# A depthwise filter pipeline that runs one step less ahead, with two operations in another order

## The chip, the cores and the metric

The kernel runs on one core of one Trainium2 chip. The metric is device time in microseconds (us), lower is better. Three runs of the kernel before took 2370.55 to 2381.43 us, median 2379.72 us.

A core has four engines that compute, each with its own instruction stream: TensorE (PE; its weight loads are listed as PEld), VectorE (DVE), ScalarE (ACT) and GpSimd (POOL). SyncE (SP) issues the transfers. They meet only at semaphores.

## The reference

Two layers on x of shape (32, 64, 128, 128) in float32, batch by channel by height by width:

```python
x = x + _L0_conv_ref(_gn(x), L0_conv_weights1)   # Hartley transform, 20 x 20 modes mixed over channels, and back
x = x + _L1_conv_ref(_gn(x))                     # Sobel filters across and down, then a square root

def _gn(v, G=32, eps=1e-5):      # two channels to a group
    g = v.reshape(B_, G, C_ // G, H_, W_)
    return ((g - mean(g)) / sqrt(var(g) + eps)).reshape(v.shape)

def _depthwise_sobel(x):         # _L1_conv_ref
    gx = conv(x, [[-1, 0, 1], [-2, 0, 2], [-1, 0, 1]])    # each channel by itself, SAME
    gy = conv(x, [[1, 2, 1], [0, 0, 0], [-1, -2, -1]])
    return sqrt(gx * gx + gy * gy + 1e-8)
```

Only 20 x 20 of the frequencies of a plane are kept, so the first layer adds to each plane of 128 x 128 a product of small matrices: basis (transposed) times coefficients times basis.

## The kernel before

The 2048 planes (batch by channel) lie with the height on the 128 partitions. The kernel has three parts. `pass1` reads x once and gathers the 20 x 20 modes and the sums for the statistics. `mix` multiplies the modes by the weights and works out means and variances. `pass2` reads x again, adds the first layer, filters, and writes the output. The change is in `pass2` alone.

`pass2` goes in 256 steps of 8 planes. Step r of the text is `at(i, r)` in the code; n is used for it below. The buffer `xpad` holds the planes of 8 steps. For the planes of one step the work goes like this:

- TensorE `second_axis` (L989): four products of coefficients and basis into `v_ps`. ScalarE `copy_v` (L1070) copies them to `v_sb`, which has two buffers. TensorE `first_axis` (L1001): two products with the basis into `y_ps`, which has one buffer.
- VectorE `centre` (L1163): x = x + y in `xpad`, once y is there and the load of x has landed.
- POOL `neighbours` (L945): the sum of each pixel and its right neighbour, into `pairs` (two buffers). The sum is then split in two parts for the matmuls: ScalarE `high` (L1064) rounds it to `p_hi`, and POOL `low` (L950) takes the rest, `p_lo` = pairs - p_hi.
- TensorE `across` and `down` (L1009), each in two halves h of four planes: sixteen stencil matmuls in all, four to a half and a direction, into `g_ps`. `across` waits for `low` of its step.
- ScalarE `square_across` (L1077) and `square_down` (L1083), VectorE `add` (L1169), ScalarE `roots` (L1090), VectorE `finish` (L1192): square, add, take the root, and add it with the mean to x. Each comes once per half. `finish` is two instructions a half, and so is `roots`.
- SyncE stores the planes of step n (L916), waits until they are stored, and loads those of step n + 8 in their place (L188).

The order is written out by hand: each engine has a function `step` that says what it does in step n, and waits on semaphores hold the data apart. Before, in step n, TensorE runs `second_axis(n+4)`, `first_axis(n+3)`, `across(n)`, `down(n)`; ScalarE `copy_v(n+4)`, `high(n+1)`, the squares of n, a coefficient operation in 8 of 32 steps (L1101 to L1112), `roots(n)`; VectorE `finish(n-1)`, `centre(n+3)`, `copy_coef` in 11 of 32 steps, `add(n)`; POOL `low(n+1)`, `neighbours(n+3)`. In those 11 steps TensorE also transposes coefficients (L977) between `across` and `down`, for the next pair of tiles (32 steps). The last pair has neither coefficient operations nor transposes. The engines that use `over_steps` run 64 steps to a turn of a hardware loop, with a step before it and 63 behind it written out.

Of the kernel before, what the change touches and what calls it, by code (L numbers as in the profile page):

```python
# [818 lines left out]
def pass2(nc, sb, ps, sem, mat, x_p, out_p, mats, xpad, modes, rows, corner, mscale, x_in):  # L819

    ctx = ExitStack()
    with ctx:
# [63 lines left out]
        def at(i, r):  # L886

            return i * PERIOD + r

        def before(i, r, n):  # L890

            return isinstance(i, int) and at(i, r) < n

        def beyond(i, r):
            return isinstance(i, int) and at(i, r) >= ALL
# [4 lines left out]
        def group(i, r):  # L900

            g = r % PSTEPS - T_STEP
            return g if 0 <= g < TGRP and not beyond(i, r - r % PSTEPS + PSTEPS) else None
# [32 lines left out]
        @block.gpsimd  # L936
        def _(pool):
            for par in range(2):
                nc.gpsimd.memset(coef_t[:, par, :, NB:PITCH], 0.0).then_inc(cleared, 1)
            nc.gpsimd.memset(xpad[:, :, :, 0:W + 2:W + 1], 0.0).then_inc(padded, 1)  # L940

            def neighbours(i, r):
                pool.wait_ge(centred, at(i, r) + 1)
                plane = xpad[:, r % XSTEPS]
                nc.gpsimd.tensor_tensor(pairs[:, r % 2, :, 0:W + 1], plane[:, :, 0:W + 1], plane[:, :, 1:W + 2],  # L945
                                        ALU.add).then_inc(paired, 1)

            def low(i, r):
                pool.wait_ge(hi_ready, at(i, r) + 1)
                nc.gpsimd.tensor_tensor(p_lo[:, r % 2, :, 0:W + 1], pairs[:, r % 2, :, 0:W + 1],  # L950
                                        p_hi[:, r % 2, :, 0:W + 1].bitcast(FP32), ALU.subtract).then_inc(lo_ready, 1)

            def step(i, r):
                if not beyond(i, r + 1):
                    low(i, r + 1)
                if not beyond(i, r + 3):
                    pool.wait_ge(lo_ready, at(i, r) + 2)
                    neighbours(i, r + 3)

            pool.wait_ge(padded, 1)  # L960
            neighbours(0, 0)
            neighbours(0, 1)
            low(0, 0)
            pool.wait_ge(lo_ready, 1)
            neighbours(0, 2)
            over_steps(pool, step)

        @block.tensor
        def _(pe):
            def transposes(i, r, g):  # L970

                t = pair_of(i, r) + 1
                if g == 0:
                    pe.wait_ge(coef_ready, 2 * t + 2)
                pe.wait_ge(v_out, at(i, r) + 5)
                for j in range(4 * g, min(4 * g + 4, NB)):
                    mm = nc.tensor.transpose(t_ps[:, j - 4 * g, :], coef[:, j].rearrange("p q k -> p (q k)"), mat("ident"))  # L977
                mm.then_inc(pe_t, 1)
# [57 lines left out]
            first_axis(0, 0)  # L1036
            second_axis(0, 2)
            first_axis(0, 1)
            second_axis(0, 3)
            first_axis(0, 2)  # L1040

            def step(i, r):
                if not beyond(i, r + 4):
                    second_axis(i, r + 4, group(i, r - 1) if r else None)
                if not beyond(i, r + 3):
                    first_axis(i, r + 3)
                pe.wait_ge(lo_ready, at(i, r) + 1)
                across(i, r, 0)
                across(i, r, 1)
                if group(i, r) is not None:  # L1050
                    transposes(i, r, group(i, r))
                down(i, r, 0)
                down(i, r, 1)
# [5 lines left out]
        def _(act):  # L1059
# [60 lines left out]
                nc.scalar.activation(coef_t[:, 0, :, 4 * g:4 * g + n].rearrange("k p j -> k j p"),  # L1120
                                     tile0_ps[g % len(tile0_ps)][:, 0:n, :], ACT.Copy).then_inc(tile0_act, 1)
            act.wait_ge(setup, 1)
            for u in range(4):
                copy_v(0, u)
            high(0, 0)

            def step(i, r):
                if not beyond(i, r + 4):
                    copy_v(i, r + 4)
                if not beyond(i, r + 1):  # L1130
                    high(i, r + 1)
                square_across(i, r, 0)
                square_across(i, r, 1)
                square_down(i, r, 0)
                square_down(i, r, 1)
                n = r % PSTEPS - COEF_STEP
                if 0 <= n < 8 and not beyond(i, r - r % PSTEPS + PSTEPS):
                    if n == 0:
                        act.wait_ge(pe_t, (pair_of(i, r) + 1) * TGRP)
                    coefficients(pair_of(i, r) + 1, n // 2, n % 2)  # L1140
                    if n == 1:
                        corners(pair_of(i, r) + 1)
                roots(i, r, 0)
                roots(i, r, 1)
# [4 lines left out]
        def _(dve):  # L1149
# [61 lines left out]
            dve.sem_inc(coef_out, TGRP)  # L1211
            centre(0, 0)
            centre(0, 1)
            centre(0, 2)

            def step(i, r):
                if not before(i, r, 1):
                    finish(i, r - 1, 0)
                    finish(i, r - 1, 1)
                if not beyond(i, r + 3):  # L1220
                    centre(i, r + 3)
                if group(i, r) is not None:
                    copy_coef(i, r, group(i, r))
                add(i, r, 0)
                add(i, r, 1)
# [19 lines left out]
```

## Time and profile before

| | |
|---|---|
| median of three runs | 2379.72 us (2370.55 to 2381.43) |
| the profiled execution, its own time | 2381.43 us |
| its span, from the first to the last instruction | 2379.4 us |
| granted TensorE clock, mean of the span | 0.973 |
| PE busy | 2216.2 us, 93% |
| ACT busy | 1984.9 us, 83% |
| DVE busy | 1805.4 us, 76% |
| POOL busy | 1612.6 us, 68% |
| share of 16 DMA engines' time | 61.9% (queue q1) |

The profiled execution took 2.0 us more than its span; that much lies outside the first and last instruction. The shares are means over the three parts. Matmuls are pipelined, so the duration of one (0.4 us) is longer than the distance from one to the next, and the starts are what counts. In the rows of waits, an idle spell of an engine is put down to the operation that ended last among those it waited for; "issue" means that the profile shows nothing that it waited for.

### The profile page before, as it was taken

How to read it: one execution, taken by the hardware profiler on the slowest of the kernel's cores; microseconds unless marked ns; L12 is line 12 of the kernel's file. 1: busy time of each engine (PE TensorE's matmuls, PEld its weight loads, DVE VectorE, ACT ScalarE, POOL GpSimd, SP SyncE). 2: the span in 40 equal slices, each digit the busy share in tenths (PEclk: the TensorE clock that was granted, in tenths of full speed). 3: DMA queues.
4: the chain of work that ended last, by engine and by line, in shares of the span. 5: the costliest groups of instructions: out<-in, count | busy, mean ns of one | idle time of the engine just before them, and what ended most of it. 6: DMA issues, size and time to landing. Idle time of an engine off the chain costs nothing.

```text
span 2379.4 us, 61113 instructions
## 1 busy us (share of the span) xinstructions
PE 2216.2 (93%) x21212; PEld 1625.6 (68%) x21212; DVE 1805.4 (76%) x2714; ACT 1984.9 (83%) x3700; POOL 1612.6 (68%) x916
## 2 busy tenths in 40 slices
PE   5999999999992587999999999999999999999998
PEld 4777777777782575666666666666666666666665
DVE  4888888888867155887887887886787787787777
ACT  5888888888863326999999989988989989989988
POOL 4766666676643025777777777777777777777776
PEclk9999999999996787999999999999999999999999
DMA  7777777777736421666666665666666666666666
GB/s 206 203 200 205 200 198 207 198 201 197 207 95 138 100 56 54 186 182 182 186 178 193 180 187 170 192 178 183 190 178 184 188 178 182 190 177 189 190 189 186
DMA packets 808889, 421.41 MB, mean 177 GB/s; under 512 B 20912, under 2 KB 807344, under 8 KB 807472
## 3 DMA queue, kind: packets, MB, share of 16 engines
q1 hardware_dynamic: 808624, 417.86, 61.9%
q8 instruction: 169, 2.77, 0.5%
q14 instruction: 96, 0.79, 0.1%
HBM read 283.56 MB, written 134.22 MB: 176 GB/s over the span
## 4 chain that ended last, share of the span: by engine, by line
PE 42%; DMA 10%; SPq 4%; issue 3%; ACT 3%; DVE 1%; ACTq 0%; POOLq 0%; POOL 0%; DVEq 0%
PE g_ps L1009 30%; DMA out<-xbuf 9%; PE y_ps L1001 7%; PE v_ps L989 5%; SPq L188 2%; SPq L916 1%; PE v_ps L977 1%; ACT gx L1077 1%; DMA xbuf<-x 1%; DVE g_ps L1169 1%; ACT g_ps L1090 1%; ACT g_ps L1083 1%; ACT p_hi L1064 0%; DVE xbuf L1163 0%; ACT v_sb L1070 0%
## 5 line engine op out<-in xcount | busy, mean ns | idle before, releaser
L1009 PE MATMUL g_ps<-p_hi,stencil 128*128 128x512 f32 x2048 | 852.2, 416 | 6.3 <-DVE xbuf L1192 3.7
L950 POOL TENSOR_TENSOR p_lo<-pairs,p_hi 128x1032 fp32r<-128x1032 f32 x256 | 617.1, 2411 | 309.2 <-ACT p_hi L1064 309.2
L1009 PE MATMUL g_ps<-p_lo,stencil 128*128 128x512 f32 x2048 | 818.1, 399 | 0.0
L1009 PEld LDWEIGHTS g_ps<-p_hi,stencil 128*128 128x128 f32 x2048 | 387.1, 189 | 284.1 <-POOL p_lo L950 135.5
L945 POOL TENSOR_TENSOR pairs<-xbuf 128x1032 f32<-128x1032 f32 x256 | 488.3, 1907 | 53.1 <-POOL p_lo L950 30.3
L1192 DVE SCALAR_TENSOR_TENSOR xbuf<-xbuf,rows,g_ps 128x256 f32<-128x256 f32 x1024 | 434.1, 477 | 87.1 <-ACT g_ps L1090 70.3
L1169 DVE TENSOR_TENSOR g_ps<-gx,g_ps 128x512 f32<-128x512 f32 x512 | 348.4, 695 | 171.2 <-ACT g_ps L1083 164.6
L290 POOL TENSOR_TENSOR m_lo<-xbuf,m_hi 128x512 fp32r<-128x512 f32 x256 | 305.7, 1194 | 225.2 <-ACT m_hi L400 224.0
L1009 PEld LDWEIGHTS g_ps<-p_lo,stencil 128*128 128x128 f32 x2048 | 387.7, 189 | 81.6
L1090 ACT ACTIVATE g_ps<-g_ps,rows 128x256 f32<-128x256 f32 x1024 | 406.0, 446 | 41.8 <-DVE g_ps L1169 25.5
L481 DVE TENSOR_REDUCE rows<-square 128x1024 f32 (+1 forms) x256 | 311.1, 1215 | 116.1 <-ACT square L432 116.1
L1083 ACT ACTIVATE g_ps<-g_ps 128x512 f32<-128x512 f32 x512 | 303.1, 602 | 71.7 <-PE g_ps L1009 69.2
L1163 DVE TENSOR_TENSOR xbuf<-xbuf,y_ps 128x1024 f32<-128x1024 f32 x256 | 311.2, 1216 | 60.5 <-DMA xbuf<-x 50.2
L350 PE MATMUL t_ps<-first_sb,xbuf 128*64 128x64 f32 x8192 | 293.0, 226 | 52.7 <-ACT tmodes L436 30.0
L350 PEld LDWEIGHTS t_ps<-first_sb,xbuf 128*64 128x64 f32 x8192 | 259.8, 138 | 115.9 <-issue 70.4
L1077 ACT ACTIVATE gx<-g_ps 128x512 f32<-128x512 f32 x512 | 281.9, 618 | 4.1 <-PE g_ps L1009 4.1
L1064 ACT ACTIVATE p_hi<-pairs 128x1032 fp32r<-128x1032 f32 x256 | 277.1, 1083 | 0.0
L1001 PE MATMUL y_ps<-v_sb,mats_sb 41*128 41x512 f32 x1024 | 267.3, 599 | 5.5 <-DVE xbuf L1163 5.5
L432 ACT ACTIVATE square<-xbuf 128x1024 f32<-128x1024 f32 x256 | 267.8, 1046 | 0.0
L400 ACT ACTIVATE m_hi<-xbuf 128x512 fp32r<-128x512 f32 x256 | 161.3, 630 | 91.3 <-PE z_ps L361 91.3
L989 PEld LDWEIGHTS v_ps<-mats_sb,coef_t 41*128 41x128 f32 x2048 | 135.8, 188 | 101.4 <-issue 72.8
L436 ACT ACTIVATE tmodes<-t_ps 128x328 f32<-128x328 f32 x256 | 189.8, 741 | 0.0
(120 smaller groups left out, 2412.6 us busy)
## 6 DMA issues: line engine op xcount, KB each, us to landing
xbuf<-x SPq DMA_DIRECT2D x256, 512.0 KB, 5.2
xbuf<-x SPq DMA_DIRECT2D x512, 256.0 KB, 3.2
out<-xbuf SPq DMA_DIRECT2D x512, 256.0 KB, 3.5
xbuf<-weights SPq DMA_DIRECT2D x8, 800.0 KB, 11.4
wmix<-weights SPq DMA_DIRECT2D x8, 800.0 KB, 13.9
second_sb<-second SPq DMA_DIRECT2D x1, 1230.0 KB, 8.4
mats_sb<-mats SPq DMA_DIRECT2D x1, 704.0 KB, 6.6
first_sb<-first SPq DMA_DIRECT2D x1, 32.0 KB, 5.6
```

The costliest lines, as they stand in the source:

```text
L290: nc.gpsimd.tensor_tensor(x_lo[:, g, :, 1:65], xbuf[:, k % SLOTS, HALF * g:HALF * (g + 1), 64:], x_hi[:, g, :, 1:65].bitcast(FP32), ALU.su ...
L350: mm = nc.tensor.matmul(t_ps[g][side, p, :], xbuf[:, k % SLOTS, HALF * g + p, side], first[:], start=True, stop=True)
L481: nc.vector.tensor_reduce(rows[:, 1, bass.ds(i, 1), p0:p0 + HALF], square[:, g], axis=AX.X, op=ALU.add).then_inc(summed, 1)
L945: nc.gpsimd.tensor_tensor(pairs[:, r % 2, :, 0:W + 1], plane[:, :, 0:W + 1], plane[:, :, 1:W + 2], ALU.add).then_inc(paired, 1)
L950: nc.gpsimd.tensor_tensor(p_lo[:, r % 2, :, 0:W + 1], pairs[:, r % 2, :, 0:W + 1], p_hi[:, r % 2, :, 0:W + 1].bitcast(FP32), ALU.subtract) ...
L1001: mm = nc.tensor.matmul(y_ps[:, e], mat("basis")[k, :], v_sb[k, r % 2], start=True, stop=True)
L1009: mm = nc.tensor.matmul(g_ps[h][:, axis], stencil[:, m, :], p[:, r % 2, 4 * h:4 * h + 4, o:o + W], start=n == 0, stop=n == len(todo) - 1)
L1083: nc.scalar.activation(f, f, ACT.Square).then_inc(squared_down, 1)
L1090: a = nc.scalar.activation(f, f, ACT.Sqrt, bias=EPS_SOBEL, scale=inv_var[:, bass.ds(group_planes(i, r, h, k), 1)])
L1163: V.tensor_tensor(xs, xs, y_ps[:], ALU.add).then_inc(centred, 1)
L1169: V.tensor_tensor(f, gx2[:, h], f, ALU.add).then_inc(added, 1)
L1192: v = V.scalar_tensor_tensor(xs, xs, mean[:, bass.ds(group_planes(i, r, h, k), 1)], g_ps[h][:, 1, 2 * k:2 * k + 2], ALU.add, ALU.add)
```

## The change

In every engine's `step` the work that runs ahead is moved one step closer: `second_axis` from n+4 to n+3, `first_axis` from n+3 to n+2, `copy_v` from n+4 to n+3, `centre` from n+3 to n+2, `neighbours` from n+3 to n+2. The start-up has one call less of each. The wait of the transposes counts one copy less. Two orders change as well. POOL runs `neighbours` ahead of `low` in a step, and `neighbours(n+2)` waits for `low(n)` where `neighbours(n+3)` waited for `low(n+1)`: the reader of the same buffer of `pairs`. VectorE runs `centre` between the two halves of `finish`.

```diff
@@ pool @@
             def step(i, r):
+                if not beyond(i, r + 2):
+                    pool.wait_ge(lo_ready, at(i, r) + 1)
+                    neighbours(i, r + 2)
                 if not beyond(i, r + 1):
                     low(i, r + 1)
-                if not beyond(i, r + 3):
-                    pool.wait_ge(lo_ready, at(i, r) + 2)
-                    neighbours(i, r + 3)
...
             low(0, 0)
-            pool.wait_ge(lo_ready, 1)
-            neighbours(0, 2)
@@ tensor @@
-                pe.wait_ge(v_out, at(i, r) + 5)
+                pe.wait_ge(v_out, at(i, r) + 4)
...
-            second_axis(0, 3)
-            first_axis(0, 2)
 
             def step(i, r):
-                if not beyond(i, r + 4):
-                    second_axis(i, r + 4, group(i, r - 1) if r else None)
                 if not beyond(i, r + 3):
-                    first_axis(i, r + 3)
+                    second_axis(i, r + 3, group(i, r - 1) if r else None)
+                if not beyond(i, r + 2):
+                    first_axis(i, r + 2)
@@ scalar @@
-            for u in range(4):
+            for u in range(3):
                 copy_v(0, u)
...
-                if not beyond(i, r + 4):
-                    copy_v(i, r + 4)
+                if not beyond(i, r + 3):
+                    copy_v(i, r + 3)
@@ vector @@
-            centre(0, 2)
 
             def step(i, r):
                 if not before(i, r, 1):
                     finish(i, r - 1, 0)
+                if not beyond(i, r + 2):
+                    centre(i, r + 2)
+                if not before(i, r, 1):
                     finish(i, r - 1, 1)
-                if not beyond(i, r + 3):
-                    centre(i, r + 3)
```

VectorE, one step inside the hardware loop, before. L1192 is `finish` (two instructions a half, each with a register read, ISA), L1163 is `centre`, L1169 is `add`:

```order
455 L1192 ISA [waits p2_rooted]
456 L1192 SCALAR_TENSOR_TENSOR xbuf<-xbuf,rows,g_ps 128x2x128
457 L1192 ISA
458 L1192 SCALAR_TENSOR_TENSOR xbuf<-xbuf,rows,g_ps 128x2x128
459 L1192 ISA [waits p2_rooted]
460 L1192 SCALAR_TENSOR_TENSOR xbuf<-xbuf,rows,g_ps 128x2x128
461 L1192 ISA
462 L1192 SCALAR_TENSOR_TENSOR xbuf<-xbuf,rows,g_ps 128x2x128
463 L1160 REGISTER_ALU
464 L1163 TENSOR_TENSOR xbuf<-xbuf,y_ps 128x2x4x128 [waits p2_x_in6,p2_pe_y]
465 L1166 ISA
466 L1169 TENSOR_TENSOR g_ps<-gx,g_ps 128x512 [waits p2_squared_down,p2_squared_across]
```

The same step in the changed kernel, where these lines are L1188, L1159 and L1165:

```order
454 L1188 ISA [waits p2_rooted]
455 L1188 SCALAR_TENSOR_TENSOR xbuf<-xbuf,rows,g_ps 128x2x128
456 L1188 ISA
457 L1188 SCALAR_TENSOR_TENSOR xbuf<-xbuf,rows,g_ps 128x2x128
458 L1156 REGISTER_ALU
459 L1159 TENSOR_TENSOR xbuf<-xbuf,y_ps 128x2x4x128 [waits p2_x_in5,p2_pe_y]
460 L1188 ISA [waits p2_rooted]
461 L1188 SCALAR_TENSOR_TENSOR xbuf<-xbuf,rows,g_ps 128x2x128
462 L1188 ISA
463 L1188 SCALAR_TENSOR_TENSOR xbuf<-xbuf,rows,g_ps 128x2x128
464 L1162 ISA
465 L1165 TENSOR_TENSOR g_ps<-gx,g_ps 128x512 [waits p2_squared_down,p2_squared_across]
```

`centre` has moved up by one half of `finish`, and it takes the load buffer of one step earlier (x_in5 for x_in6).

POOL, around the entry of the hardware loop, as a piece of the difference (L945 is `neighbours`, L950 is `low`, L880 is the loop):

```order
 L950 TENSOR_TENSOR p_lo<-pairs,p_hi 128x8x129 [waits p2_hi_ready]
-L945 TENSOR_TENSOR pairs<-xbuf 128x8x129 [waits p2_centred,p2_lo_ready]
 L880 UNCONDITIONAL_BRANCH
 L880 ISA
-L950 TENSOR_TENSOR p_lo<-pairs,p_hi 128x8x129 [waits p2_hi_ready]
 L943 REGISTER_ALU [waits p2_lo_ready]
 L945 TENSOR_TENSOR pairs<-xbuf 128x8x129 [waits p2_centred]
```

The two operations take turns before and after the change. What has moved is the distance: one `neighbours` less has been done when the loop begins, and from there on each `low` stands behind the `neighbours` of the plane group after it, not two groups after it.

## Rows read from the trace of the kernel before

**Rows 1.** Timeline, start of the second pass: start us, duration us, engine, line, operation.
```profile
925.26 0.80 PE L1009 MATMUL g_ps<-p_hi,stencil 128*128 128x512 f32 x1
...
925.86 0.63 PE L1009 MATMUL g_ps<-p_lo,stencil 128*128 128x512 f32 x1
```
**Rows 2.** Timeline of a step without transposes, all engines.
```profile
1500.89 0.70 ACT L1105 ACTIVATE coef<-modes,mscale 128x400 f32 x1
...
1501.48 1.54 ACT L1090 ACTIVATE g_ps<-g_ps,rows 128x256 f32<-128x256 f32 x4
...
1501.74 0.50 PE L1009 MATMUL g_ps<-p_hi,stencil 128*128 128x512 f32 x1
...
1502.44 1.66 DVE L1192 SCALAR_TENSOR_TENSOR xbuf<-xbuf,rows,g_ps 128x256 f32<-128x256 f32 x4 [0.50 <-ACT g_ps L1090]
...
1504.01 1.22 DVE L1163 TENSOR_TENSOR xbuf<-xbuf,y_ps 128x1024 f32<-128x1024 f32 x1
...
1505.37 0.39 PE L1009 MATMUL g_ps<-p_lo,stencil 128*128 128x512 f32 x1
...
1506.24 1.03 PE L1001 MATMUL y_ps<-v_sb,mats_sb 41*128 41x512 f32 x4
...
1507.13 1.91 POOL L945 TENSOR_TENSOR pairs<-xbuf 128x1032 f32<-128x1032 f32 x1 [0.16 <-POOL p_lo L950]
...
1507.20 0.50 PE L1009 MATMUL g_ps<-p_hi,stencil 128*128 128x512 f32 x1
```
**Rows 3.** Busy time by stretch: us, PE, PEld, DVE, ACT, POOL, PEclk, DMA share, GB/s.
```profile
1000.00:1200.00 200.00, 200.00 (x1046) 135.88 (x1045) 162.07 (x263) 185.09 (x364) 151.77 (x72) 1.00 0.62 183
```
**Rows 4.** Timeline of a step with transposes.
```profile
1577.11 0.50 PE L1009 MATMUL g_ps<-p_hi,stencil 128*128 128x512 f32 x1
...
1581.26 0.39 PE L1009 MATMUL g_ps<-p_lo,stencil 128*128 128x512 f32 x1
...
1581.69 0.58 ACT L1083 ACTIVATE g_ps<-g_ps 128x512 f32<-128x512 f32 x1 [0.36 <-PE g_ps L1009]
...
1582.27 1.75 ACT L1090 ACTIVATE g_ps<-g_ps,rows 128x256 f32<-128x256 f32 x4
...
1583.09 0.51 PE L1009 MATMUL g_ps<-p_hi,stencil 128*128 128x512 f32 x1
...
1583.23 0.87 DVE L1192 SCALAR_TENSOR_TENSOR xbuf<-xbuf,rows,g_ps 128x256 f32<-128x256 f32 x2 [0.15 <-ACT g_ps L1090]
```
**Rows 5.** Waits, 925 to 2380 us: who waited for whom, us, times, longest.
```profile
POOL p_lo L950 <- ACT p_hi L1064: 309.2, 254, 4.5
...
DVE xbuf L1163 <- DMA xbuf<-x: 50.2, 53, 2.2
...
PEld v_ps L989 <- DVE coef_t L1156: 25.7, 63, 1.2
...
DVE xbuf L1192 <- issue: 7.4, 5, 3.6
```
**Rows 6.** Waits of SyncE's queue, whole span.
```profile
SPq L188 <- DMA out<-xbuf: 817.7, 248, 5.2
```
**Rows 7.** Timeline, VectorE and POOL at the start of the pass.
```profile
914.92 1.22 DVE L1163 TENSOR_TENSOR xbuf<-xbuf,y_ps 128x1024 f32<-128x1024 f32 x1 [3.45 <-PE y_ps L1001]
...
916.29 1.91 POOL L945 TENSOR_TENSOR pairs<-xbuf 128x1032 f32<-128x1032 f32 x1 [14.60 <-DVE xbuf L1163]
...
919.70 1.91 POOL L945 TENSOR_TENSOR pairs<-xbuf 128x1032 f32<-128x1032 f32 x1 [1.51 <-DVE xbuf L1163]
...
921.57 2.38 POOL L950 TENSOR_TENSOR p_lo<-pairs,p_hi 128x1032 fp32r<-128x1032 f32 x1
```
**Rows 8.** Timeline, POOL and TensorE in the last three steps.
```profile
2362.12 2.40 POOL L950 TENSOR_TENSOR p_lo<-pairs,p_hi 128x1032 fp32r<-128x1032 f32 x1 [0.69 <-ACT p_hi L1064]
...
2364.57 0.50 PE L1009 MATMUL g_ps<-p_hi,stencil 128*128 128x512 f32 x1 [1.01 <-POOL p_lo L950]
...
2369.39 0.50 PE L1009 MATMUL g_ps<-p_hi,stencil 128*128 128x512 f32 x1 [0.78 <-POOL p_lo L950]
```
**Rows 9.** Busy time by stretch, the last full steps; columns as in rows 3.
```profile
2355.00:2370.00 15.00, 12.51 (x51) 9.08 (x51) 10.35 (x20) 13.96 (x28) 10.70 (x5) 1.00 0.82 243
```

## The prediction

> **What bounds the kernel now.** I read the page first, then the waits of the second pass, then single steps. The second pass runs from its first stencil matmul, at 925.26 us [rows 1], to the end of the span at 2379.4 us; nothing before it is touched. It has 256 steps, n = 0 to 255. Write A(n) for the start of the first stencil matmul of step n. A plain step takes 1507.20 - 1501.74 = 5.46 us from A to A [rows 2]: sixteen matmuls, the last of which starts at 1505.37 (A + 3.63), the product for v, then the one for y from 1506.24 (A + 4.50), and 0.96 us later the next A. TensorE hardly rests in it: from 1000 to 1200 us it is busy for 200.00 of 200 us [rows 3]. A step that also transposes four coefficient planes takes 1583.09 - 1577.11 = 5.98 us [rows 4]. Per pair of tiles (32 steps, 11 with transposes) that is 21 x 5.46 + 11 x 5.98 = 180.4 us. So TensorE paces the pass. POOL's idle time, 309.2 us in front of 254 `low` operations, all ended by ScalarE's `high` [rows 5], is slack: `low` still ends about when TensorE is ready for the next A. The store, wait, load chain of SyncE keeps up with the steps too; its wait for the stores is 817.7 us in 248 rounds, 3.3 us each [rows 6].
>
> **The change part by part.** No arithmetic goes or comes. ScalarE's `copy_v`, TensorE's two products, VectorE's `centre` and POOL's `neighbours` run one step less ahead. TensorE, ScalarE and SyncE issue the same instructions in the same places of a step, only for another plane. I cost that at nothing by itself: v(n+3) is copied at the start of step n and first used in step n+1. Two things are more than a shift. On VectorE, `centre(n+2)` now stands between the two halves of `finish(n-1)`. On POOL, `low(n+1)` now stands behind `neighbours(n+2)`, which waits for `centre(n+2)` of the same step; before, `centre(n+3)` had a whole step until POOL came to it. So behind POOL's wait `low(n+1)` is queued, and TensorE waits for that at A(n+1). This closes a ring over two steps:
> A(n-1), matmuls down, `square_down`, `roots` first half, `finish(n-1)` first half, `centre(n+2)`, `neighbours(n+2)`, `low(n+1)`, A(n+1).
> Link by link:
> - A to the start of `roots`: the last matmul starts at A + 3.63 [rows 2]; the second `square_down` starts 1581.69 - 1581.26 = 0.43 us after it, and `roots` 1582.27 - 1581.69 = 0.58 us after that [rows 4]: 4.64 us.
> - start of `roots` to start of `finish`, first half: 1583.23 - 1582.27 = 0.96 us [rows 4].
> - two of the four `finish` instructions: four of them and the step to `centre` take 1504.01 - 1502.44 = 1.57 us [rows 2], so two take 0.79.
> - `centre` to `neighbours`: where POOL did wait for VectorE, 916.29 - 914.92 = 1.37 us [rows 7].
> - `neighbours` to `low`, with no wait between: 921.57 - 919.70 = 1.87 us [rows 7].
> - `low` to A: near the end, where TensorE really waited, 2364.57 - 2362.12 = 2.45 us [rows 8].
>
> The sum is 12.08 us for two steps, 6.04 a step against TensorE's 5.46: in plain steps the ring decides. A coefficient operation on ScalarE puts 1501.48 - 1500.89 = 0.59 us in front of `roots` [rows 2]. With transposes `roots` starts 1582.27 - 1577.11 = 5.16 us after A [rows 4], 0.52 more than 4.64.
>
> What else waits stays clear of it. The y that `centre(n+2)` reads is done at A(n-1) + 4.50 + 1.03 = 5.53 [rows 2], before the first half of `finish` lets `centre` go at 4.64 + 0.96 + 0.79 = 6.39. `high(n+1)` only needs data of the step before, and ScalarE comes to it behind `roots(n-1)` (1.54 us [rows 2]) and one copy, while `low(n+1)` cannot start before 2.45 us ahead of A(n+1), about 5 us after `roots(n-1)`. The second half of `finish` comes one `centre` later (1.22 us [rows 2]), and the store with it, but it is asked for again only eight steps on; TensorE's second group down needs it at about A + 2.8 and has it at A + 2.4.
>
> The even and the odd steps form two chains that run side by side, and each takes half of the steps. For the even one: 127 hops x 12.08 = 1534.2 us; 7 pairs with 4 coefficient steps each, 28 x 0.59 = 16.5; with 6 transposing steps each, 42 x 0.52 = 21.8. That is 1572.5 us from A(0) to A(254). The last step has nothing left to centre and follows back to back: 4.0 us. From A(255) to the end it takes 2379.4 - 2369.39 = 10.0 us, as before [rows 8]. The loop's stalls, in which VectorE waits for nothing that the profile shows, stay: 7.4 us [rows 5]. A(0) I leave at 925.3: `low(0)` ends at 921.57 + 2.38 = 923.95 [rows 7] whatever follows, so a shorter start-up can be worth 1.3 us, and the slow first matmuls eat it. Sum: 925.3 + 1572.5 + 4.0 + 10.0 + 7.4 = 2519.2 us of span. The profiled execution took 2381.4 us with a span of 2379.4, so 2521.2, **2521 us**. That is 140 us or 5.9% more than the profiled run, itself 1.7 us above the median of the three.
>
> Bounds: no row shows POOL waiting for VectorE inside the hardware loop, where a wait reads a register. POOL's own wait costs 0.16 us there [rows 2]. If three of the links take 0.08 more in the loop, the hop is 12.3 and the time 2551. If instead the links take 0.12 less together, the hop is 11.96 and the time 2506; and if the 7.4 us of stalls also hide in the new slack, 2498.
>
> **The rivals.**
> Rival 1: TensorE keeps the pace and the time is the same, 2381 us. It holds if the plain ring is under 2 x 5.46 = 10.9 us, so if 1.2 us of my six links is not there. All six are read directly, so I see no place for it: 0.03.
> Rival 2: faster. TensorE keeps the pace, and `centre`, which now waits 50.2 us in 53 places for a load, gets each load one step earlier than it needs it. Then VectorE's copy of the coefficients behind it is early, and TensorE's weight load no longer waits 25.7 us for that copy [rows 5]: 2381.4 - 25.7 = 2356 us. It needs the same 1.2 us: 0.03.
> Rival 3: the clock. TensorE would now wait about 0.6 us in each plain step. Against a fall speak the last steps, where it already waits 1.01 and 0.78 us in steps of 5 us and is busy for 12.51 of 15 us, at a granted clock of 1.00 [rows 8, 9]. For it speaks the start of the pass, right behind a stretch with long waits, where a matmul takes 0.63 us [rows 1] and not 0.39 [rows 2]. A step at that level costs 16 x 0.24 = 3.8 us more. If a tenth of the steps were slow, that adds 26 x 3.8 = 99 us: 2620 us. Chance 0.05. The Trainium skill (TensorE: Matmul & The Clock Gate, A second HAM failure mode: psum-queue depth-cycling) tells of a kernel whose short idle spells between groups of matmuls made the clock swing between its two levels. By that rule this kernel would be a candidate; its own last steps do not agree with it.
> Rival 4: the store, wait, load chain takes over, since a store's two halves are now issued apart. Today a round fits in the mean step of (2369.39 - 925.26) / 255 = 5.66 us. My ring's mean step is 6.19. If a round grew by 0.8 us, to 6.5, it would set the pace: 256 x 0.3 = 77 us more, 2598 us. I see no reason for the growth, since less is moved per us: 0.04.
> Rival 5: half of the effect. `finish` is out of the way because `roots` starts earlier than I think, and y alone holds `centre` back. The hop is then 12.08 - 0.78 = 11.30: 2521 - 99 = 2422 us. 0.05.
>
> **How the numbers follow.** My forecast has 0.80, and its bounds reach from 2498 to 2551. I widen them to 2487 and 2560, since several links rest on one row each; the five rivals, 0.20, stay outside. A change of 0.5% (12 us) is about what a measurement of this kernel can tell from none. Faster: rival 2, 0.03. Same: rival 1, 0.03. Slower: all the rest, 0.94.
>
> **What would show it.** Right: steps of 6.2 us in the mean, perhaps unequal in turn, since each chain goes by itself and two neighbours need only 5.46 between them; POOL's idle time in front of `neighbours`, ended by `centre`, of roughly 254 x (6.19 - 1.91 - 2.40) = 480 us, and little in front of `low`; TensorE's weight load waiting for `low` in nearly every step; POOL's two operations and `centre` in the chain that ended last; the 50.2 us of waits for loads gone; the clock near 0.97. Wrong: POOL's idle time still ended by `high`; a plain step near 5.5; `centre` waiting for a load; a granted clock under 0.95 in the second pass.

## The result, and the profile after

The changed kernel takes 2495.2 us (median of 4 runs, 2494.77 to 2496.35), the kernel before 2378.14 us (4 runs, 2370.55 to 2381.43). The ratio is 1.0498, 95% interval 1.0471 to 1.0524: 5% slower. Forecast were 2521 us, range 2487 to 2560, with 0.94 on slower. The profiled execution has a span of 2493.9 us at a mean granted clock of 0.976.

The page of the changed kernel: busy time, the chain that ended last, and two groups of instructions (busy, mean ns | idle before, releaser). In this kernel `centre` is L1159, `neighbours` L945, `low` L950, the stencil matmuls L1007, `finish` L1188, `square_down` L1079, `roots` L1086.

```profile
PE 2227.6 (89%) x21212; PEld 1619.0 (65%) x21212; DVE 1803.3 (72%) x2714; ACT 2011.3 (81%) x3700; POOL 1593.9 (64%) x916
...
PE 21%; POOL 21%; DVE 10%; ACT 6%; issue 5%; DVEq 1%; POOLq 0%; ACTq 0%
...
L945 POOL TENSOR_TENSOR pairs<-xbuf 128x1032 f32<-128x1032 f32 x256 | 488.2, 1907 | 492.7 <-DVE xbuf L1159 492.6
...
L950 POOL TENSOR_TENSOR p_lo<-pairs,p_hi 128x1032 fp32r<-128x1032 f32 x256 | 609.4, 2380 | 1.7 <-ACT p_hi L1060 1.7
```

The busy times are those of before to within 1.4%. The chain is not: POOL, which had 0% of it before, now has 21%, and VectorE 10% for 1%. Waits of the changed kernel, 925 to 2494 us (who waited for whom: us, times, longest):

```profile
POOL pairs L945 <- DVE xbuf L1159: 476.5, 253, 5.9
...
PEld g_ps L1007 <- POOL p_lo L950: 318.9, 254, 2.1
...
PE g_ps L1007 <- POOL p_lo L950: 107.7, 193, 2.1
...
PEld g_ps L1007 <- DVE xbuf L1188: 12.9, 38, 1.4
...
POOL p_lo L950 <- ACT p_hi L1060: 1.7, 1, 1.7
```

POOL's idle time has moved whole: the 309.2 us in front of `low`, ended by `high` [rows 5], have become 1.7, and 476.5 us now stand in front of `neighbours`, ended by `centre`. TensorE's weight load waits for `low` in 254 steps. No wait of `centre` for a load is left (50.2 us before [rows 5]).

Timeline of one turn of the ring inside the hardware loop, from the first stencil matmul of one step to that of the second next. It answers to [rows 2, 4]:

```profile
1647.63 0.50 PE L1007 MATMUL g_ps<-p_hi,stencil 128*128 128x512 f32 x1 [0.59 <-POOL p_lo L950]
...
1651.26 0.41 PE L1007 MATMUL g_ps<-p_lo,stencil 128*128 128x512 f32 x1
...
1651.70 0.58 ACT L1079 ACTIVATE g_ps<-g_ps 128x512 f32<-128x512 f32 x1 [0.37 <-PE g_ps L1007]
...
1652.27 1.75 ACT L1086 ACTIVATE g_ps<-g_ps,rows 128x256 f32<-128x256 f32 x4
...
1653.22 0.87 DVE L1188 SCALAR_TENSOR_TENSOR xbuf<-xbuf,rows,g_ps 128x256 f32<-128x256 f32 x2
...
1654.01 1.22 DVE L1159 TENSOR_TENSOR xbuf<-xbuf,y_ps 128x1024 f32<-128x1024 f32 x1
...
1655.31 1.91 POOL L945 TENSOR_TENSOR pairs<-xbuf 128x1032 f32<-128x1032 f32 x1 [1.83 <-DVE xbuf L1159]
...
1657.17 2.38 POOL L950 TENSOR_TENSOR p_lo<-pairs,p_hi 128x1032 fp32r<-128x1032 f32 x1
...
1659.61 0.51 PE L1007 MATMUL g_ps<-p_hi,stencil 128*128 128x512 f32 x1 [0.55 <-POOL p_lo L950]
```

Two steps take 1659.61 - 1647.63 = 11.98 us; TensorE alone would need 2 x 5.46. The reader should follow the starts downward: each one waits for the row above it. Nothing in the nine rows is new or slower than before; what is new is that they stand in one row.

**What POOL does is not changed.** The change exchanges the two calls in POOL's `step` and lowers the index of one of them, and the two undo each other. Before, POOL runs `low(n+1)`, `neighbours(n+3)`, `low(n+2)`, `neighbours(n+4)`; now `neighbours(n+2)`, `low(n+1)`, `neighbours(n+3)`, `low(n+2)`. With the start-up calls in front, both are `neighbours` 0, `neighbours` 1, `low` 0, `neighbours` 2, `low` 1, `neighbours` 3, and so on. POOL at the start of the pass (L945 is `neighbours`, L950 is `low`), first in the kernel before, then in the changed kernel:

```profile
921.57 2.38 POOL L950 TENSOR_TENSOR p_lo<-pairs,p_hi 128x1032 fp32r<-128x1032 f32 x1
924.03 1.91 POOL L945 TENSOR_TENSOR pairs<-xbuf 128x1032 f32<-128x1032 f32 x1
925.89 2.39 POOL L950 TENSOR_TENSOR p_lo<-pairs,p_hi 128x1032 fp32r<-128x1032 f32 x1
```

```profile
922.17 2.37 POOL L950 TENSOR_TENSOR p_lo<-pairs,p_hi 128x1032 fp32r<-128x1032 f32 x1
924.62 1.91 POOL L945 TENSOR_TENSOR pairs<-xbuf 128x1032 f32<-128x1032 f32 x1
926.49 2.39 POOL L950 TENSOR_TENSOR p_lo<-pairs,p_hi 128x1032 fp32r<-128x1032 f32 x1
```

All 512 operations of POOL in the pass come in the same sequence in both traces; only the place where the hardware loop begins differs. In both kernels `low(n+1)` stands right behind `neighbours(n+2)`, not two groups behind as the section on the change has it. What is new is that `centre(n+2)` has moved from VectorE's step n-1 to its step n, and POOL has not moved with it.

### The profile page after: what moved, and what is told of

It is laid out like the page before. It is cut to its first block, busy times and chain, and to the rows that moved or that the text cites. A ratio compares the mean times of both kernels' runs of the same rounds, so it can differ in the third digit from the quotient of the medians.

```text
span 2493.9 us, 61110 instructions
## 1 busy us (share of the span) xinstructions
PE 2227.6 (89%) x21212; PEld 1619.0 (65%) x21212; DVE 1803.3 (72%) x2714; ACT 2011.3 (81%) x3700; POOL 1593.9 (64%) x916
## 4 chain that ended last, share of the span: by engine, by line
PE 21%; POOL 21%; DVE 10%; ACT 6%; issue 5%; DVEq 1%; POOLq 0%; ACTq 0%
PE g_ps L1007 20%; POOL p_lo L950 12%; POOL pairs L945 9%; DVE xbuf L1159 6%; ACT g_ps L1079 3%; DVE xbuf L1188 3%; ACT g_ps L1086 2%; DVE g_ps L1165 1%; PE v_ps L975 1%; DVEq L1188 0%; DVE coef L1192 0%; ACT gx L1073 0%; PE y_ps L999 0%; ACT coef_t L1116 0%; PE g_ps L1027 0%
## 5 line engine op out<-in xcount | busy, mean ns | idle before, releaser
L1007 PE MATMUL g_ps<-p_hi,stencil 128*128 128x512 f32 x2048 | 852.2, 416 | 115.4 <-POOL p_lo L950 107.7
L1007 PE MATMUL g_ps<-p_lo,stencil 128*128 128x512 f32 x2048 | 815.0, 398 | 0.0
L945 POOL TENSOR_TENSOR pairs<-xbuf 128x1032 f32<-128x1032 f32 x256 | 488.2, 1907 | 492.7 <-DVE xbuf L1159 492.6
L1007 PEld LDWEIGHTS g_ps<-p_hi,stencil 128*128 128x128 f32 x2048 | 386.4, 189 | 417.8 <-POOL p_lo L950 322.6
L1165 DVE TENSOR_TENSOR g_ps<-gx,g_ps 128x512 f32<-128x512 f32 x512 | 356.5, 696 | 360.3 <-ACT g_ps L1079 360.3
L950 POOL TENSOR_TENSOR p_lo<-pairs,p_hi 128x1032 fp32r<-128x1032 f32 x256 | 609.4, 2380 | 1.7 <-ACT p_hi L1060 1.7
L1188 DVE SCALAR_TENSOR_TENSOR xbuf<-xbuf,rows,g_ps 128x256 f32<-128x256 f32 x1024 | 445.5, 476 | 60.4 <-ACT g_ps L1086 40.8
L1007 PEld LDWEIGHTS g_ps<-p_lo,stencil 128*128 128x128 f32 x2048 | 386.6, 189 | 77.6
L1079 ACT ACTIVATE g_ps<-g_ps 128x512 f32<-128x512 f32 x512 | 298.3, 583 | 168.8 <-PE g_ps L1007 165.2
L1086 ACT ACTIVATE g_ps<-g_ps,rows 128x256 f32<-128x256 f32 x1024 | 410.0, 445 | 24.9 <-DVE g_ps L1165 0.6
L1159 DVE TENSOR_TENSOR xbuf<-xbuf,y_ps 128x1024 f32<-128x1024 f32 x256 | 310.9, 1214 | 7.9 <-PE y_ps L999 7.9
L1073 ACT ACTIVATE gx<-g_ps 128x512 f32<-128x512 f32 x512 | 289.1, 610 | 12.5 <-PE g_ps L1007 10.9
```

The costliest lines, as they stand in the source:

```text
L1007: mm = nc.tensor.matmul(g_ps[h][:, axis], stencil[:, m, :], p[:, r % 2, 4 * h:4 * h + 4, o:o + W], start=n == 0, stop=n == len(todo) - 1)
L1073: nc.scalar.activation(gx2[:, h], g_ps[h][:, 0].rearrange("p n w -> p (n w)"), ACT.Square)\
L1079: nc.scalar.activation(f, f, ACT.Square).then_inc(squared_down, 1)
L1086: a = nc.scalar.activation(f, f, ACT.Sqrt, bias=EPS_SOBEL, scale=inv_var[:, bass.ds(group_planes(i, r, h, k), 1)])
L1159: V.tensor_tensor(xs, xs, y_ps[:], ALU.add).then_inc(centred, 1)
L1165: V.tensor_tensor(f, gx2[:, h], f, ALU.add).then_inc(added, 1)
```

## The experiments

As written, the change has three parts: shorter distances, POOL's order (`neighbours` ahead of `low`), VectorE's order. The experiments were planned by these parts, with the theory that POOL's order together with the shorter distances closes the ring through `centre`. What the kernels execute divides otherwise:

- D: on TensorE, ScalarE and VectorE the work that runs ahead comes one step closer.
- N: on POOL too, `neighbours` really comes one place later: `low(n+1)`, then `neighbours(n+2)`. Only e1 and e5 have this; the kernel before, the changed kernel and all other runs have one sequence on POOL.
- V: `centre` between the halves of `finish`.

The theory then reads: D closes the ring, and N opens it again. Rivals: the shorter run-ahead itself costs the time, whatever POOL does, or VectorE's order does. The table comes first. The kernel before was measured again beside each group of runs, with medians of 2380 to 2385 us, so the ratios are what to compare.

| kernel | what differs from before, as executed | median us | ratio to before, 95% interval |
|---|---|---|---|
| changed kernel | D, V | 2495.2 | 1.0498 (1.0471 to 1.0524) |
| e1 | D, N, V | 2421.3 | 1.0164 (1.0128 to 1.02) |
| e2 | nothing but where POOL's loop begins | 2379.5 | 0.9979 (0.996 to 0.9998) |
| e3 | D | 2684.9 | 1.1283 (1.1214 to 1.1353) |
| e4 | D, `centre` first of all | 2429.3 | 1.0193 (1.0156 to 1.0229) |
| e5 | D, N | 2380.3 | 1.0005 (0.9991 to 1.0019) |
| e6 | e3 with TensorE's gaps filled | 2625.2 | 1.1027 (1.1005 to 1.1049) |
| e7 | SyncE's order | 2373.1 | 0.9975 (0.9961 to 0.999) |
| e8 | SyncE's order, POOL as in e2 | 2373.1 | 0.9967 (0.9953 to 0.9981) |
| e9 | V | 2419.6 | 1.0171 (1.0142 to 1.02) |

**e1: POOL's order put back.**

```diff
 def step(i, r):                    # POOL, changed kernel
-    if not beyond(i, r + 2):
-        pool.wait_ge(lo_ready, at(i, r) + 1)
-        neighbours(i, r + 2)
     if not beyond(i, r + 1):
         low(i, r + 1)
+    if not beyond(i, r + 2):
+        pool.wait_ge(lo_ready, at(i, r) + 1)
+        neighbours(i, r + 2)
```

> The changed kernel with POOL's order alone put back: low(n+1) ahead of neighbours(n+2). All the shorter distances stay, centre stays between the halves of finish. My theory (the ring through centre, neighbours and low costs the time, because low stands behind neighbours of the same step): the two-step ring is cut. What is left is a ring of one step on POOL and ScalarE: low to neighbours 2.55 us, neighbours to high 1.93, high to low 1.16, together 5.64 us, a little over TensorE's 5.46. Expected 2378 + 178 x 0.18 = 2410 us, and POOL idle in front of low again, ended by high. Rival (the shorter run-ahead itself costs the time, whatever POOL's order): it stays near 2495 us.

This does not restore POOL's sequence of before. `low` goes first again, but `neighbours` keeps its new index, so POOL now runs `low(n+1)` ahead of `neighbours(n+2)`. Two `low` follow each other at the start of the pass:

```profile
921.04 4.72 POOL L950 TENSOR_TENSOR p_lo<-pairs,p_hi 128x1032 fp32r<-128x1032 f32 x2
```

Measured 2421.3 us. The rival (2495) falls, and the ring goes. But the 2410 of the expectation came close by luck: the ring of POOL and ScalarE from which they were worked out does not bind, as e5 shows, which has the same code on POOL and takes 2380. Waits of this run, 925 us to the end:

```profile
POOL p_lo L950 <- ACT p_hi L1060: 396.9, 254, 5.8
...
PEld g_ps L1007 <- DVE xbuf L1188: 78.3, 157, 3.1
```

The new entry is the second: TensorE waits for `finish`. That is settled by e5 and e9.

**e2: POOL's order alone, on the kernel before.**

```diff
 def step(i, r):                    # POOL, kernel before
+    if not beyond(i, r + 2):
+        pool.wait_ge(lo_ready, at(i, r) + 1)
+        neighbours(i, r + 2)
     if not beyond(i, r + 1):
         low(i, r + 1)
-    if not beyond(i, r + 3):
-        pool.wait_ge(lo_ready, at(i, r) + 2)
-        neighbours(i, r + 3)
```

> The kernel before with only POOL's part of the change: in step n neighbours(n+2), then low(n+1). centre still runs three steps ahead and behind both halves of finish. My theory: low behind neighbours harms only when neighbours must wait for centre of the same step; here that plane was centred a step earlier, so TensorE keeps the pace: 2378 us, within 8. Rival (POOL's order alone costs it, since low comes 1.9 us later in POOL's step): each step has neighbours in front of low, the step becomes at least 6 us and the time near 2490.

Measured 2379.5 us. The expectation was met, but the run tests less than was meant: POOL's 512 operations come in the same sequence as in the kernel before. It shows that `low(n+1)` behind `neighbours(n+2)` is harmless while the plane was centred a step earlier, and that was already the state of the kernel before. The exchange in the text of `step` is no condition of the ring.

**e3: both halves of `finish` first, then `centre(n+2)`.**

```diff
                 if not before(i, r, 1):
                     finish(i, r - 1, 0)
-                if not beyond(i, r + 2):
-                    centre(i, r + 2)
-                if not before(i, r, 1):
                     finish(i, r - 1, 1)
+                if not beyond(i, r + 2):
+                    centre(i, r + 2)
```

> The changed kernel with VectorE's order put back: both halves of finish(n-1), then centre(n+2). My theory: the two-step ring gets the second half of finish as a further link, 0.79 us or more (the second half waits for its roots, 0.83 us after the first): hop 11.97 + 0.8 = 12.8 us, so 2495 + 127 x 0.82 = 2599 us. Rival (y alone holds centre back, or the change of VectorE's order is what costs): no change, or faster than 2495.

This leaves D alone. The direction was right and 86 us of the size were missing: 2684.9 us. The mean granted clock of the execution is 0.942, the lowest of all these kernels. TensorE's timeline in this run, four steps in a row:

```profile
2507.49 0.51 PE L1007 MATMUL g_ps<-p_hi,stencil 128*128 128x512 f32 x1 [1.76 <-POOL p_lo L950]
...
2512.99 0.50 PE L1007 MATMUL g_ps<-p_hi,stencil 128*128 128x512 f32 x1
...
2520.25 0.51 PE L1007 MATMUL g_ps<-p_hi,stencil 128*128 128x512 f32 x1 [1.74 <-POOL p_lo L950]
...
2520.96 0.63 PE L1007 MATMUL g_ps<-p_hi,stencil 128*128 128x512 f32 x1
...
2534.55 0.79 PE L1007 MATMUL g_ps<-p_hi,stencil 128*128 128x512 f32 x1 [1.73 <-POOL p_lo L950]
```

Its stretches (us, PE, PEld, DVE, ACT, POOL, granted clock, DMA share, GB/s):

```profile
1000.00:2300.00 1300.00, 1127.11 (x5541) 761.32 (x5540) 863.38 (x1387) 1019.24 (x1942) 803.09 (x378) 0.95 0.52 153
...
2510.00:2515.00 5.00, 5.00 (x28) 3.28 (x27) 3.41 (x7) 4.19 (x9) 2.93 (x2) 1.00 0.42 120
2515.00:2520.00 5.00, 3.51 (x21) 2.03 (x19) 3.73 (x7) 4.55 (x11) 4.04 (x2) 1.00 0.64 189
2520.00:2525.00 5.00, 4.75 (x14) 3.74 (x15) 1.30 (x2) 2.02 (x4) 3.75 (x3) 0.66 0.39 114
2525.00:2530.00 5.00, 5.00 (x28) 3.29 (x27) 4.11 (x7) 4.53 (x10) 0.73 (x1) 1.00 0.54 158
```

From 2507.49 to 2520.25 two steps take 12.76 us, the 12.8 of the expectation. The two chains have drifted apart: one step is back to back (5.50 us), the other has the whole gap, 1.7 us. Behind one of these gaps the matmuls last 0.63 us and the granted clock of the stretch is 0.66, so part of it ran at the lower of TensorE's two levels (1.2 GHz, not 2.4). The next two steps take 2534.55 - 2520.25 = 14.30 us, 1.5 more. In the whole pass the matmuls of 54 steps ran in part or wholly at the lower level. All but the first of them stand behind waits of 1.2 to 3.7 us, most of 1.7 to 2.2, and make up 53 x 1.5 = 80 of the 86 us. The rest is in links that are a little longer than expected: inside the hardware loop a plain hop without a slow step takes 12.9 us. Not every gap of that length does it: the one of 1.76 us did not, nor did 36 others of more than 1.5 us.

**e4: `centre(n+2)` ahead of both halves of `finish(n-1)`.**

```diff
+                if not beyond(i, r + 2):
+                    centre(i, r + 2)
                 if not before(i, r, 1):
                     finish(i, r - 1, 0)
-                if not beyond(i, r + 2):
-                    centre(i, r + 2)
-                if not before(i, r, 1):
                     finish(i, r - 1, 1)
```

> The changed kernel with centre(n+2) ahead of both halves of finish(n-1). My theory: roots and finish fall out of the ring; it then goes A(n-1), the matmuls, the products for v and y (start of y at A + 4.50), centre 1.1 us after that, neighbours 1.33, low 1.86, next A 2.43: 11.2 us for two steps, 5.6 a step in plain ones. 2495 - 127 x 0.75 = 2400 us. Rival (some other wait in the same step paces it): stays within 20 us of 2495.

Measured 2429.3 us. `roots` and `finish` have left the two-step ring, 66 us came back. The other 29 did not, because of a ring that I had not counted. TensorE's first group down waits for the first half of `finish`, now behind `centre`; in this run TensorE's weight load waits 87.7 us in 183 places for `finish` (L1188). In plain steps the distance from `low` to `low` is 5.76 us, in every step, which speaks for a ring of one step. A plain step of this run:

```profile
1656.70 0.51 PE L1007 MATMUL g_ps<-p_hi,stencil 128*128 128x512 f32 x1
...
1658.90 0.58 ACT L1079 ACTIVATE g_ps<-g_ps 128x512 f32<-128x512 f32 x1 [0.35 <-PE g_ps L1007]
...
1659.59 0.69 DVE L1165 TENSOR_TENSOR g_ps<-gx,g_ps 128x512 f32<-128x512 f32 x1 [0.24 <-ACT g_ps L1079]
...
1660.42 1.22 DVE L1159 TENSOR_TENSOR xbuf<-xbuf,y_ps 128x1024 f32<-128x1024 f32 x1
...
1661.56 1.65 DVE L1188 SCALAR_TENSOR_TENSOR xbuf<-xbuf,rows,g_ps 128x256 f32<-128x256 f32 x4
...
1662.48 0.51 PE L1007 MATMUL g_ps<-p_hi,stencil 128*128 128x512 f32 x1
```

From the first matmul down to the second `square_down` it takes 2.20 us, to its `add` 0.69, to `centre` 0.83, to `finish` 1.14, and over the two instructions of its first half to the next first matmul down 0.92. Together 5.78, for 5.46 of TensorE alone. No run takes a link out of this ring.

**e5: POOL's and VectorE's orders put back, so that all distances are one shorter, POOL's too.**

```diff
 # the changed kernel with the edits of e1 and of e3 together
```

> The changed kernel with both orders put back (POOL low first, VectorE both halves of finish first), so that the shorter distances alone are left. My theory: with low ahead of neighbours the place of centre among the halves of finish carries no weight, since nothing of the same step waits for it: like the run with POOL's order alone put back, 2421 us, within 10; or a few us faster, since finish is earlier and TensorE's second group down does not wait. Rival (VectorE's new order pays for itself wherever it stands): slower by some 20 us or more, 2441 and up.

Measured 2380.3 us, ratio 1.0005 (0.9991 to 1.0019). One step less of run-ahead costs nothing that can be measured when all four engines take it (D and N together). D alone costs 305 us (e3), so what matters is that POOL was left behind. The expectation was wrong in size: it had e1's 2421 again. e1 differs from e5 in VectorE's order alone, so e1's 41 us belong to that order, and the rival of this expectation holds.

**e6: e3 with the products for y done twice.** The second time gives the same values; it only fills TensorE's wait.

```diff
-                for e in range(2):
+                for e in (0, 1, 0, 1):
                     k = slice(64 * e, 64 * e + NB)
                     mm = nc.tensor.matmul(y_ps[:, e], mat("basis")[k, :], v_sb[k, r % 2], start=True, stop=True)
```

> The kernel with both halves of finish first (2685 us, where I had expected 2599), with each pair of products for y done twice over, the same values again: 0.43 us x 2 more work for TensorE in every step, put into the time in which it waits for low. In the run without it some waits of 1.7 us were followed by a whole step of matmuls lasting 0.63 us and a granted clock of 0.66. Theory (the waits of TensorE lower its clock, which is the missing 86 us): the gaps shrink from 1.9 to about 1 us, the clock stays at 1.00, the time falls to 2600 to 2625 us although TensorE does 220 us more work. Rival (the missing 86 us are a longer ring, say late loads or VectorE): no gain, 2685 us or more.

Measured 2625.2 us against 2684.9: with about 220 us more work TensorE's kernel is 60 us faster. A stretch of e6:

```profile
1000.00:2300.00 1300.00, 1277.15 (x6518) 822.33 (x6517) 902.73 (x1440) 1066.30 (x2010) 829.05 (x392) 1.00 0.54 159
```

The granted clock is 1.00, where e3 has 0.95 over the same stretch. That shows that at least 60 of the missing 86 us of e3 were the clock. It can be more, since the added matmuls cost something of their own: two transposing steps of one chain take 13.5 us here and 13.3 in e3 without a slow step.

**e7: on the kernel before, the next store ahead of the wait for the last one.**

```diff
+            store(0, 0)
             with sp.Fori(0, PAIRS - 1) as t:
                 for r in range(PSTEPS):
-                    store(t, r)
+                    store(t + (r + 1) // PSTEPS, (r + 1) % PSTEPS)
                     load_next(t, r)
             for r in range(PSTEPS):
-                store(PAIRS - 1, r)
+                if r + 1 < PSTEPS:
+                    store(PAIRS - 1, r + 1)
                 if r + XSTEPS < PSTEPS:
                     load_next(PAIRS - 1, r)
```

> The kernel before with one change in SyncE's order: the store of step n+1 is issued ahead of the wait for the store of step n and its load, so the 3.3 us for a store to land pass beside other work. Theory (in the last third of the pass centre waits for late loads, 50.2 us in 53 places, and some of that reaches TensorE: the pair from step 192 took 183.1 us where the pairs from 32 and 96 took 180.1 and 182): no waits for loads, 4 to 10 us less, about 2370 us. Rival (these waits are hidden): 2378 us.

Measured 2373.1 us, ratio 0.9975 (0.9961 to 0.999): a small gain of the size expected. Its interval is clear of 1, but e2, which executes what the kernel before does, also came out at 0.9979. For a real gain speaks that all ten runs lie between 2371.2 and 2376.6 us, where the kernel before reaches 2386.8. Waits of SyncE's queue in this run, whole span:

```profile
SPq L916 <- DVE xbuf L1194: 892.4, 512, 37.1
```

SyncE now waits for `finish` and no longer for its own stores (817.7 us before [rows 6]), and `centre` waits for no load.

**e8: e2 and e7 together.**

> Both things together that cost nothing or gained: POOL's order of the changed kernel with the full distances elsewhere, and SyncE's store of step n+1 ahead of the load of step n. If the first is worth 0 to 5 us and the second 4 to 10, this is the fastest: 2365 to 2372 us. Rival (both only remove the same late loads, or neither does anything): equal to the faster of the two alone, 2371 to 2379 us.

Measured 2373.1 us, ratio 0.9967 (0.9953 to 0.9981): no better than e7 within the intervals. That is as it must be, since POOL's sequence is the same in both. In e2's profile `centre` waits for loads 3.5 us in 5 places and not 50.2 in 53. The sequence on POOL did not do that. The profile of the kernel before is of the slowest of its four executions, and e2's is of the fastest of its ten, so these waits probably differ from one execution to the next; the other difference, where POOL's loop begins, was not separated from that.

**e9: VectorE's order alone, on the kernel before.**

```diff
                 if not before(i, r, 1):
                     finish(i, r - 1, 0)
+                if not beyond(i, r + 3):
+                    centre(i, r + 3)
+                if not before(i, r, 1):
                     finish(i, r - 1, 1)
-                if not beyond(i, r + 3):
-                    centre(i, r + 3)
```

> The kernel before with only VectorE's part of the change: centre(n+3) between the halves of finish(n-1). POOL has low first and nothing of the same step waits for centre, so the two-step ring does not exist. Theory (the price of this order is that the second half of finish, and with it the bank of g_ps that TensorE's second group down needs, comes one centre, 1.1 to 1.2 us, later; the shorter distances have no part in it): as in the run with the shorter distances and the same order, 2421 us, within 8. Rival (the 41 us of that run need the shorter distances, since centre then also waits for y of its own step): 2380 us.

Measured 2419.6 us, ratio 1.0171 (1.0142 to 1.02), the same as e1, so the shorter distances have no part in it and the rival falls. Timeline of this run, one step with a coefficient operation (`finish` is L1192, `centre` L1163):

```profile
1334.94 0.50 PE L1009 MATMUL g_ps<-p_hi,stencil 128*128 128x512 f32 x1 [0.33 <-DVE xbuf L1192]
...
1336.19 0.58 ACT L1083 ACTIVATE g_ps<-g_ps 128x512 f32<-128x512 f32 x1 [0.58 <-PE g_ps L1009]
1336.68 0.64 ACT L1105 ACTIVATE coef<-modes,mscale 128x400 f32 x1
1337.22 1.53 ACT L1090 ACTIVATE g_ps<-g_ps,rows 128x256 f32<-128x256 f32 x4
...
1338.16 0.98 DVE L1192 SCALAR_TENSOR_TENSOR xbuf<-xbuf,rows,g_ps 128x256 f32<-128x256 f32 x2 [0.59 <-ACT g_ps L1090]
...
1339.05 1.21 DVE L1163 TENSOR_TENSOR xbuf<-xbuf,y_ps 128x1024 f32<-128x1024 f32 x1
...
1340.18 0.87 DVE L1192 SCALAR_TENSOR_TENSOR xbuf<-xbuf,rows,g_ps 128x256 f32<-128x256 f32 x2
...
1341.10 0.50 PE L1009 MATMUL g_ps<-p_hi,stencil 128*128 128x512 f32 x1 [0.44 <-DVE xbuf L1192]
```

The first and the last row are TensorE's second group down, one step apart: 1341.10 - 1334.94 = 6.16 us, of which 1340.18 - 1339.05 = 1.13 are `centre`. This is the ring of VectorE's order: down, `square_down`, the coefficient operation, `roots`, `finish`, `centre`, second half of `finish`, down. It is mostly 6.0 to 6.2 us long with a coefficient operation, against TensorE's 5.46, and 5.6 without. From first stencil matmul to first stencil matmul, the 56 steps with a coefficient operation took 346.6 us for 316.2 in the kernel before, 30 more, and the 78 plain ones inside the loop 441.8 for 428.9, 13 more. The others took about 4 us less, and together that is the 39 us by which this pass is longer.

## Why the prediction was right, and where it was off

- **TensorE paces the kernel before, POOL's 309 us are slack.** Shown: e5 takes away a step of run-ahead on all four engines and changes nothing.
- **The ring of two steps closes.** Right: `low(n+1)` stands behind `neighbours(n+2)`, which waits for `centre(n+2)` of the same step. e5 moves POOL along, and with that the ring opens: 2380 us against the 2685 of e3. With VectorE's new order in both, it is e1's 2421 against 2495. The rival that the ring is hidden (0.03) and the faster one (0.03) fall with the result.
- **Two parts are more than a shift.** Half right. VectorE's order is. POOL's is not: the prediction has `neighbours` run one step less ahead and takes its place ahead of `low` as new, but POOL's sequence is that of before. The ring came out right all the same, since of POOL it uses only that `low(n+1)` follows `neighbours(n+2)`, and of the change only the new place of `centre`.
- **The links.** Forecast and measured, in the ring shown above: A to `roots` 4.64 and 4.64; `roots` to `finish` 0.96 and 0.95; two `finish` 0.79 and 0.79; `centre` to `neighbours` 1.37 and 1.30; `neighbours` to `low` 1.87 and 1.86; `low` to A 2.45 and 2.44. Sum 12.08 and 11.98.
- **The sum was 26 us too high.** From A(0) = 924.60 to A(254) = 2479.43 the even chain took 1554.8 us; the prediction has 1572.5 + 7.4 = 1579.9. Three terms were mis-sized. (a) Plain hops: 11.98 inside the hardware loop and 11.85 in the written-out steps behind it, for 12.08; the 57 together took 680.3 us, for 57 x 12.08 = 688.6: 8.3 us. (b) Hops with transposes: 42 of them took 519.2 us, for 42 x 12.60 = 529.2: 10.0 us. (c) Coefficient hops and stalls: 28 hops took 355.3 us with the stalls in them, for 28 x 12.67 + 7.4 = 362.2: 6.9 us. Together 25.2. Within (c) it is the price of the coefficient operation that was too high: most of these hops take 12.4 us inside the loop, so the operation costs 0.4 and not 0.59. The stalls did not hide. The hops over the two turns of the hardware loop, from n = 64 and from n = 128, took 14.62 and 14.40 us; the first of them lies between these rows, with 2.82 us of "issue" in front of `finish` in it:

```profile
1318.90 0.50 PE L1007 MATMUL g_ps<-p_hi,stencil 128*128 128x512 f32 x1 [0.36 <-POOL p_lo L950]
...
1333.53 0.50 PE L1007 MATMUL g_ps<-p_hi,stencil 128*128 128x512 f32 x1 [0.82 <-POOL p_lo L950]
```

- **The range.** The time lies under 2498 us, the lowest case that was worked out, and that case wanted the stalls hidden, which they are not. It is inside the range because the range was widened to 2487 for links that rest on one row each, and the links were indeed what was too long.
- **What stays clear of the ring.** Here a step missed. The prediction says that the second half of `finish` comes one `centre` later and that TensorE has its bank in time (A + 2.4 for 2.8). In the changed kernel that is nearly so, 12.9 us of waits in 38 places, because the ring leaves room. But the order is not free: as e9 shows it costs 40 us by itself as soon as TensorE would keep its own pace. What the prediction priced at nothing is a second ring, hidden behind the first.
- **The clock.** The rival (0.05) did not come in the changed kernel: 1.00 from 1000 to 2300 us, with waits of about 0.6 us. It did come in e3, with gaps of 1.7 us, though a slow step cost 1.5 us there and not the 3.8 of the rival. The rule of the Trainium skill that was weighed in the prediction (TensorE: Matmul & The Clock Gate, A second HAM failure mode: psum-queue depth-cycling), that short idle spells between groups of matmuls make the clock swing, agrees with e3, and the changed kernel shows that spells a third as long do not do it here.
- **SyncE's chain.** It did not take over: its wait for the stores is 576.1 us in 248 rounds of the changed kernel, 2.3 us each, for 3.3 [rows 6].
- **Rival 5** (y alone holds `centre` back) is what e4 makes on purpose: it ends at 2429, where the rival had 2422, and there another ring sets the pace.

How the parts add up is the most useful line of the table. D alone costs 305 us (e3), D and N together nothing (e5), V alone 40 us (e9). On top of D, V takes 190 us back: about 80 by keeping the gaps short enough for the clock, the rest by making the ring one half of `finish` shorter. Read alone, either part would have been judged wrongly.

## What to carry to other kernels

When an operation that runs ahead is moved nearer, write out for each engine the sequence that it executes, before and after, and not the text of its `step`: an exchange of two calls and a shift of an index can undo each other. Here three engines moved one step closer and POOL did not, and that made it 5%; with POOL moved too and `centre` left behind both halves of `finish`, the shorter distance was free (0.05%, e5). Then look for the first engine that now has the moved operation in front of something of the current step. Work out the ring link by link from starts to starts, and for every order also the ring through the buffers that the postponed operation would free; a ring hidden behind a longer one is priced at nothing until the longer one is mended. Before putting an operation to a new place because it helps, time it with the other parts of the change undone.

## What the runs showed of the hardware

- In e3 TensorE waits 1.7 us and more in every second step, and in 53 steps its clock was then at the lower level for a part of the step or all of it (matmuls of 0.63 us for 0.40, about 1.5 us lost). The waits of the changed kernel, about 0.6 us and nearly all under 0.85, did not do that. Filling the waits with useless matmuls gave 60 us back.
- A ring through several engines is a little longer inside the hardware loop than in the same steps written out: 11.98 and 11.85 us for two plain steps. The same links are read 0.57 and 0.49 us (`square_down` to `roots`) and 0.95 and 0.84 us (`roots` to `finish`), and `centre` to `neighbours` goes the other way, 1.30 and 1.36. Whether the waits on registers do it was not tried.
- With its wait for `high` gone, POOL's `low` follows `neighbours` 1.86 us after its start although `neighbours` lasts 1.91: in the profile the two overlap by 0.05 us.
- A turn of the hardware loop cost the changed kernel 2.0 to 2.2 us in the chain that paces it (hops of 14.62 and 14.40 us for 12.4).
